# Second layer's biases folded into its weights, with the weights centred on the chip during the first pass

## The edit

The second layer's normalised tensor gets 1 added to each feature (ScalarE's copy gets a bias of 1, VectorE's low part an added 1.0). The weights that it meets are centred: the mean over the 128 input features is subtracted from each column, and the bias divided by 128 is added to each entry. With features that sum to 128 the product then has the bias in it, and the 12 bias matmuls of q, k, v and the experts are gone; the one of the projection stays. The router's weights are centred too. The centring is done by unrounded float32 matmuls (`centred`) into banks L1, CB and Y in the head, ScalarE rounds the high parts out of these banks, VectorE subtracts the low parts. `late_parts` is gone; the stack of the projection's bias (512 columns, 1920 before) moves ahead in VectorE's order, and GpSimd sets the constants after `wup_low`. The load of samples 1 to 7 is issued behind the second layer's weights instead of before them.

```diff
@@ sync
-            sp.dma_start(xs[:, 1:B].rearrange("p b t d -> p (b t) d"), x_dram(x, 1, B - 1)).then_inc(s_x_in, 16)
             for dst, src in ((row, rows), (wqkv, w_qkv), (wex, w_ex), (wp1, w_p1), (wr1, w_r1), (wr2, w_r2)):
                 sp.dma_start(dst[:, :], src).then_inc(s_late_in, 16)
+            sp.dma_start(xs[:, 1:B].rearrange("p b t d -> p (b t) d"), x_dram(x, 1, B - 1)).then_inc(s_x_in, 16)
@@ tensor
...
                 if positive(c * E + k - 1):
                     pe.wait_ge(s_scaled, c * E + k - 1)
+                if c == 1 and k == 1:
+                    pe.wait_ge(s_l1_ready, 3)
...
                 o = QB[t % 2][:, 0:3 * C]
-                mm(o, ones_s[:, :], row_s[:, R_QKV:R_QKV + 3 * C], stop=False)
-                mm(o, xh1[:, s], wqkv_h[:, :], False, False)
+                mm(o, xh1[:, s], wqkv_h[:, :], True, False)
...
                 o = UP[n % 2][:, :]
-                mm(o, ones_s[:, :], row_s[:, R_EXP + half * 4 * C:R_EXP + (half + 1) * 4 * C], stop=False)
-                mm(o, xh1[:, s], wex_h[:, h], False, False)
+                mm(o, xh1[:, s], wex_h[:, h], True, False)
...
+            def centred(n):
+                if n == 0:
+                    pe.wait_ge(s_late_in, 16 * 6)
+                    pe.wait_ge(s_centre, 2)
+                    mm(L1[:, 0:3 * C], centre[:, :], wqkv[:, :], stop=False)
+                    mm(L1[:, 0:3 * C], share[:, :], row[:, R_QKV:R_QKV + 3 * C], start=False)
+                    mm(L1[:, 3 * C:3 * C + F1], centre[:, :], wr1[:, :]).then_inc(s_mean_ps, 1)
+                else:
+                    if n == 1:
+                        pe.wait_ge(s_scaled, E)
+                    if n == 2:
+                        pe.wait_ge(s_x1, 1)
+                    o = [CB, Y][n - 1][:, :]
+                    mm(o, centre[:, :], wex[:, (n - 1) * 4 * C:n * 4 * C], stop=False)
+                    mm(o, share[:, :], row[:, R_EXP + (n - 1) * 4 * C:R_EXP + n * 4 * C], start=False).then_inc(s_mean_ps, 1)
...
                 m_pT(0)
+                centred(0)
+                centred(1)
                 a_sT(1)
+                centred(2)
                 l_xT(0)
@@ scalar
-                identity(xh1[:, :], L0[:, :]).then_inc(s_xh1, 1)
+                identity(xh1[:, :], L0[:, :], bias=vec[:, V_UNIT:V_UNIT + 1]).then_inc(s_xh1, 1)
...
+            def centred_high(n):
+                act.wait_ge(s_mean_ps, n + 1)
+                if n == 0:
+                    identity(wqkv_h[:, :], L1[:, 0:3 * C])
+                    identity(wr1_h[:, :], L1[:, 3 * C:3 * C + F1]).then_inc(s_mean_high, 1)
+                else:
+                    identity(wex_h[:, (n - 1) * 4 * C:n * 4 * C], [CB, Y][n - 1][:, :]).then_inc(s_mean_high, 1)
...
                 a_oh(1)
+                centred_high(0)
+                centred_high(1)
                 a_sTb(1)
+                centred_high(2)
                 l_xh(0)
@@ vector
-                v.tensor_tensor(xl1[:, :], L0[:, :], xh1[:, :].bitcast(F32), ALU.subtract).then_inc(s_xl1, 1)
+                v.scalar_tensor_tensor(xl1[:, :], L0[:, :], 1.0, xh1[:, :].bitcast(F32), ALU.add, ALU.subtract).then_inc(s_xl1, 1)
...
-            def late_parts():
-                dve.wait_ge(s_late_in, 16 * 6)
-                stack(row_s[0:2, :], row_r, row, cst[0:2, C_M2:C_M2 + 1])
-                v.memset(vv[:, :, C:C + 1], 1.0)
-                v.memset(hT[F1:F1 + 1, :], 1.0)
-                split(wqkv_h, wqkv_l, wqkv)
-                split(wr1_h, wr1_l, wr1)
-                split(wex_h, wex_l, wex).then_inc(s_l1_ready, 1)
+            def row_parts():
+                dve.wait_ge(s_late_in, 16 * 6)
+                dve.wait_ge(s_late_zero, 2)
+                stack(row_s[0:2, :], row_r, row[:, R_PROJ:NROW], cst[0:2, C_M2:C_M2 + 1])
+            def centred_low(n):
+                dve.wait_ge(s_mean_high, n + 1)
...
                 a_aggr(1)
+                row_parts()
                 m_scale(0, 1)
...
                 m_scale(0, 8)
-                late_parts()
                 m_pT(0)
...
                 l_norm(0)
+                centred_low(0)
+                centred_low(1)
+                centred_low(2)
                 l_xl(0)
@@ gpsimd
-                g.memset(row_s[:, :].bitcast(F32), 0.0).then_inc(s_rows_zero, 1)
+                g.memset(combT[:, :].bitcast(F32), 0.0).then_inc(s_rows_zero, 1)
...
+            def late_constants():
+                pool.wait_ge(s_proj_in, 16 * 4)
+                g.tensor_scalar(centre[:, :], ident, 1.0 / C, 1.0, ALU.subtract, ALU.mult).then_inc(s_centre, 1)
+                g.memset(share[:, :], 0.5 / C).then_inc(s_centre, 1)
...
+                g.memset(row_s[:, :].bitcast(F32), 0.0)
+                g.memset(vv[:, :, C:C + 1], 1.0).then_inc(s_late_zero, 1)
...
                 wup_low()
+                late_constants()
```

More of the change, by code:

```diff
@@ L37 @@
 NCONST = C_ONE + 128
-V_UP, V_PR, V_PROJ, V_SHD, V_B1 = 0, EX, EX + 1, EX + 2, EX + 3
-NVEC = EX + 4
+V_UP, V_PR, V_PROJ, V_SHD, V_B1, V_UNIT = 0, EX, EX + 1, EX + 2, EX + 3, EX + 4
+NVEC = EX + 5
 R_QKV, R_EXP, R_PROJ = 0, 3 * C, 3 * C + E * C
@@ L58, in build_program @@
         row = sb("row", [2, NROW])
-        row_r = sb("row_r", [2, NROW], FR)
-        row_s = sb("row_s", [P, NROW], FR)
+        row_r = sb("row_r", [2, T], FR)
+        row_s = sb("row_s", [P, T], FR)
         bdn = sb("bdn", [3 * E, C])
@@ L77, in build_program @@
         mhalf = sb("mhalf", [P, NT])
+        centre, share = sb("centre", [P, P]), sb("share", [2, P])
         xs = sb("xs", [P, B, NT, C])
@@ L154, in build_program @@
         s_l1_ready = sem("s_l1_ready")
+        s_centre = sem("s_centre")
+        s_mean_ps = sem("s_mean_ps")
+        s_mean_high = sem("s_mean_high")
         s_consts_ready = sem("s_consts_ready")
@@ L157, in build_program @@
         s_rows_zero = sem("s_rows_zero")
+        s_late_zero = sem("s_late_zero")
         s_bn0 = sem("s_bn0")
@@ L415, in l_hid @@
             def l_hid(c):
-                pe.wait_ge(s_l1_ready, 1)
+                pe.wait_ge(s_l1_ready, 3)
                 pe.wait_ge(s_xl1, c + 1)
@@ L484, in l_proj @@
                 pe.wait_ge(s_attT, c + 1)
-                mm(L1[:, :], ones_s[:, :], row_s[:, R_PROJ:R_PROJ + T], stop=False)
+                mm(L1[:, :], ones_s[:, :], row_s[:, :], stop=False)
                 for t in range(NT):
@@ L1235, in wdn_parts @@
                 split(wdn_h, wdn_l, wdn).then_inc(s_wdn_ready, 1)
-            def late_parts():
+            def row_parts():
                 dve.wait_ge(s_late_in, 16 * 6)
-                stack(row_s[0:2, :], row_r, row, cst[0:2, C_M2:C_M2 + 1])
-                v.memset(vv[:, :, C:C + 1], 1.0)
-                v.memset(hT[F1:F1 + 1, :], 1.0)
-                split(wqkv_h, wqkv_l, wqkv)
-                split(wr1_h, wr1_l, wr1)
-                split(wex_h, wex_l, wex).then_inc(s_l1_ready, 1)
+                dve.wait_ge(s_late_zero, 2)
+                stack(row_s[0:2, :], row_r, row[:, R_PROJ:NROW], cst[0:2, C_M2:C_M2 + 1])
+            def centred_low(n):
+                dve.wait_ge(s_mean_high, n + 1)
+                if n == 0:
+                    v.tensor_tensor(wqkv_l[:, :], L1[:, 0:3 * C], wqkv_h[:, :].bitcast(F32), ALU.subtract)
+                    v.tensor_tensor(wr1_l[:, :], L1[:, 3 * C:3 * C + F1], wr1_h[:, :].bitcast(F32), ALU.subtract).then_inc(s_l1_ready, 1)
+                else:
+                    h = slice((n - 1) * 4 * C, n * 4 * C)
+                    v.tensor_tensor(wex_l[:, h], [CB, Y][n - 1][:, :], wex_h[:, h].bitcast(F32), ALU.subtract).then_inc(s_l1_ready, 1)
             def head():
@@ L1512, in half_power @@
                     g.memset(rows_of[:, :], 0.0)
-                for rows_of in (sel_s, bdn_s, wsum_s, oh_s, combT):
+                for rows_of in (sel_s, bdn_s, wsum_s, oh_s):
                     g.memset(rows_of[:, :].bitcast(F32), 0.0)
-                g.memset(row_s[:, :].bitcast(F32), 0.0).then_inc(s_rows_zero, 1)
+                g.memset(combT[:, :].bitcast(F32), 0.0).then_inc(s_rows_zero, 1)
                 pool.wait_ge(s_memset_ready, 1)
+            def late_constants():
+                pool.wait_ge(s_proj_in, 16 * 4)
+                g.tensor_scalar(centre[:, :], ident, 1.0 / C, 1.0, ALU.subtract, ALU.mult).then_inc(s_centre, 1)
+                g.memset(share[:, :], 0.5 / C).then_inc(s_centre, 1)
+                pool.wait_ge(s_centre, 2)
+                g.memset(row_s[:, :].bitcast(F32), 0.0)
+                g.memset(vv[:, :, C:C + 1], 1.0).then_inc(s_late_zero, 1)
+                pool.wait_ge(s_late_zero, 1)
+                g.memset(hT[F1:F1 + 1, :], 1.0).then_inc(s_late_zero, 1)
+                pool.wait_ge(s_late_zero, 2)
             def wup_low():
@@ L1649 @@
     vecs[0:F1, V_B1] = a["L1_ffn_b1"]
+    vecs[:, V_UNIT] = 1.0
     rows1 = np.concatenate([a["L1_attn_bq"], a["L1_attn_bk"], a["L1_attn_bv"], a["L1_ffn_expert_b"].reshape(-1)]
```

## The program it belongs to

```python
xn = _layernorm(x)                      # (x - mean) / sqrt(var + eps): the 128 features of a token sum to zero
# attention (L1): softmax over 8 features per head on q and k, no token-by-token matrix
q, k, v = (xn @ W.T + b for W, b in ((Wq, bq), (Wk, bk), (Wv, bv)))
q, k = softmax(q), softmax(k)           # inside each of 16 heads
s = (q @ (k.T @ v) * D_inv + q) @ Wp.T + bp
# feed-forward (L1): a router picks one expert of eight
h = relu(xn @ W1 + b1)                  # 64 wide
sel = argmax(softmax(h @ W2 + b2))
g = silu(sum over e of (sel == e) * (xn @ expert_W[e] + expert_b[e]))
x = x + s * g
```

## Baseline

| stretch of the span, us | length | PE busy | DVE busy | ACT busy | POOL busy | granted TensorE clock |
|---|---|---|---|---|---|---|
| 12.0 to 36.5 (head) | 24.5 | 22.75 | 15.11 | 20.51 | 12.32 | 1.00 |
| 36.5 to 53.0 (head, late parts) | 16.5 | 7.88 | 13.78 | 5.90 | 7.02 | 0.82 |
| 53.0 to 94.0 | 41.0 | 39.65 | 29.96 | 22.89 | 26.84 | 0.95 |
| 176.0 to 217.0 (one iteration's length) | 41.0 | 39.50 | 31.78 | 24.18 | 30.30 | 1.00 |
| 320.0 to 352.0 (last sample alone) | 32.0 | 19.68 | 18.20 | 8.04 | 15.54 | 0.98 |

### Profiler output for the unedited kernel

One profiled execution on the slowest core, in us unless ns is written; L12 is line 12 of the kernel. 1 busy time (PEld: TensorE's weight loads), 2 busy tenths in 40 slices (PEclk: granted clock), 3 DMA queues, 4 the chain that ended last, 5 costly groups with the idle time before them and its releaser, 6 DMA issues.

```text
span 351.8 us, 5748 instructions
## 1 busy us (share of the span) xinstructions
PE 309.7 (88%) x1658; PEld 248.6 (71%) x1658; DVE 258.4 (73%) x810; ACT 192.9 (55%) x339; POOL 234.4 (67%) x287
## 2 busy tenths in 40 slices
PE   1889639999899989999899989999899989996972
PEld 0557428888688777888688777877788868874651
DVE  3647975688768986698768877698668875797682
ACT  3698516854478427953577427942685437821420
POOL 7239623388747986488657985498648975695194
PEclk9999967999999999999999999999999999999999
DMA  7900000000010001000000001000100001000011
GB/s 237 287 0 1 2 1 1 3 0 2 0 31 2 1 0 33 0 3 0 9 24 1 0 3 30 0 3 3 30 1 2 1 0 32 0 0 4 0 30 30
DMA packets 7284, 7.06 MB, mean 20 GB/s; under 512 B 812, under 2 KB 5828, under 8 KB 7254
## 3 DMA queue, kind: packets, MB, share of 16 engines
q1 hardware_dynamic: 7254, 6.71, 6.5%
HBM read 4.61 MB, written 2.10 MB: 19 GB/s over the span
## 4 chain that ended last, share of the span: by engine, by line
PE 47%; POOL 25%; DVE 10%; issue 10%; ACT 5%; POOLq 1%; DMA 0%; DVEq 0%; ACTq 0%
PE bank L293 43%; POOL sum L1491 8%; POOL sum L1496 7%; PE bank L303 4%; DVE xn L961 3%; POOL rs L1436 2%; POOL act_l L1483 2%; POOL sel L1501 2%; ACT act_s L730 1%; DVE prod L1195 1%; ACT act_h L677 1%; DVE row_s L1217 1%; POOL ohw L1462 1%; DVE act_c L1060 1%; POOL comb L1468 1%
## 5 line engine op out<-in xcount | busy, mean ns | idle before, releaser
L1483 POOL TENSOR_TENSOR act_l<-act_c,act_h 128x512 fp32r<-128x512 f32 x64 | 83.8, 1322 | 45.2 <-ACT act_h L677 44.6
L1060 DVE TENSOR_TENSOR act_c<-act_s,bank 128x512 f32<-128x512 f32 x64 | 43.9, 686 | 24.3 <-PE bank L293 8.8
L730 ACT ACTIVATE act_s<-bank,vec 128x512 f32<-128x512 f32 x72 | 48.9, 689 | 16.8 <-PE bank L293 16.5
L1491 POOL TENSOR_TENSOR sum<-prod 128x512 f32<-128x512 f32 x32 | 41.0, 1283 | 12.5 <-DVE prod L1195 12.5
L293 PE MATMUL bank<-row_s,ones_s 128*128 128x512 f32 (+1 forms) x104 | 41.5, 399 | 8.5 <-DVE attT L1160 7.1
L677 ACT ACTIVATE act_h<-act_c 128x512 fp32r<-128x512 f32 x64 | 39.2, 623 | 16.5 <-PE bank L293 14.6
L1195 DVE TENSOR_TENSOR prod<-bank,mask 128x512 f32<-128x512 f32 x64 | 42.7, 678 | 0.7 <-PE bank L293 0.7
L293 PE MATMUL bank<-xh,wup_h 128*128 128x512 f32 x72 | 32.1, 446 | 0.9 <-ACT act_s L730 0.3
L293 PE MATMUL bank<-act_h,wdn_h 128*128 128x512 f32 x72 | 29.8, 414 | 3.3 <-POOL act_l L1483 3.3
L1496 POOL TENSOR_TENSOR sum<-sum 128x256 f32<-128x256 f32 x32 | 30.8, 961 | 2.5
L677 ACT ACTIVATE xh<-bank 128x512 fp32r<-128x512 f32 x16 | 9.5, 594 | 41.5 <-PE bank L303 41.5
(11 more groups left out here) (164 smaller groups left out, 759.9 us busy)
## 6 DMA issues: line engine op xcount, KB each, us to landing
out<-xs SPq DMA_DIRECT2D x8, 256.0 KB, 2.3
wup<-w_up SPq DMA_DIRECT2D x1, 576.0 KB, 3.8
wdn<-w_dn SPq DMA_DIRECT2D x1, 576.0 KB
wex<-w_ex SPq DMA_DIRECT2D x1, 512.0 KB
cst<-consts SPq DMA_DIRECT2D x1, 281.5 KB, 2.9
xs<-x SPq DMA_DIRECT2D x1, 256.0 KB, 2.8
wqkv<-w_qkv SPq DMA_DIRECT2D x1, 192.0 KB
wpj<-w_pj SPq DMA_DIRECT2D x1, 64.0 KB, 2.6
```

The lines of the kernel that those rows point to most:

```text
L730: nc.scalar.activation(act_s[k][:, :], UP[k % 2][:, :], ACT.Silu, bias=vec[:, V_UP + e:V_UP + e + 1]).then_inc(s_silu, 1)
L1060: v.tensor_tensor(act_c[k % NC][:, :], act_s[k][:, :], CB[:, :], ALU.mult).then_inc(s_scaled, 1)
L1483: g.tensor_tensor(act_l[k % NR][:, :], src[:, :], act_h[k % NR][:, :].bitcast(F32), ALU.subtract).then_inc(s_act_l, 1)
L1491: g.tensor_tensor(sum4[b][:, :, :], prod[b][:, 0], prod[b][:, 1], ALU.add).then_inc(s_sum4, 1)
```

## On the chip

The kernel now needs 2.8% less time.

The changed kernel takes 345.94 us (median of 4 runs, 343.81 to 346.40) where the kernel before took 356.73 us beside it: the ratio is 0.9718, with a 95% interval of 0.9666 to 0.9769. It is faster by 2.8%, inside the predicted range.

What follows compares the result with a forecast made beforehand. PE was taken to bound the first half of each middle iteration, POOL the rest. Seven passes 9.5 us, last sample 0.6 and head 2.5 summed to 12.6 us, so 343.4 us, with 336 to 350 in 8 cases of 10.

Steps and rivals of the forecast that it cites:

- mostly the early ones count: Middle iterations: PE time shed ahead of POOL's stretch (q, k, v, two or three experts) comes off; inside it, mostly not returned.
- The gain of a step: Middle iterations: of 2.6 us of PE shed per sample, 1.2 to 1.5 us of an iteration should come off.
- The head: Head with first iteration's clock: late parts leave the chain, centring takes time but keeps PE busy; net gain about 2.5 us.
- the estimate: Head: centring of 2880 float32 columns takes about 5.9 us at full clock, against idle times of 2.94 and 1.43 us.
- the late parts' removal: Head: `m_pT` starts 1.1 us sooner, not 7, as ScalarE's gate ends at 43.74 us; centring takes back most.
- the clock: End of head and first iteration: centring keeps PE busy where its clock fell; mean granted clock 0.95, worth 2 us.
- The end: Last pass and last sample: a full iteration's gain of 1.2 to 1.5 us or a little more, plus 0.6 us.
- the seventh pass: Last of seven passes, each gaining 1.2 to 1.5 us and a little more; together about 9.5 us.
- the last sample alone: Last sample, after the seven passes: another 0.6 us gained.

## Afterwards

### Why the prediction was right, and where its terms were off

The forecast was 343.4 us, 12.6 us below the 355.97 us known then, with 336 to 350; measured were 345.94 us against 356.73 us, 10.8 us less.

**The main cause is the work that TensorE no longer does ahead of the stretch of a step in which GpSimd sets the pace.** With all 12 bias matmuls of each sample put back into the changed kernel it took 352.87 us beside 354.0 us of the kernel before, a ratio of 0.9966 where the change alone had 0.9718; the pitch of the pipeline's steps went from 37.78 back to 38.96 us (38.86 before the change).

**That mostly the early ones count was right.** The prediction held that GpSimd sets the pace of a step from the low part of the last expert (of the first layer) on, so that what TensorE sheds behind that point is mostly not returned. With the five late bias matmuls of a sample put back alone the pitch was 38.05 us and the time 346.05 us; with the seven early ones alone 38.92 us and 353.69 us.

**The gain of a step was put too high.** 1.2 to 1.5 us were forecast and 1.08 us came: 0.82 ahead of GpSimd's stretch and 0.33 inside it, where the third of GpSimd's sums no longer waits 0.25 us for its product, less 0.08 elsewhere. By the pitch of 0.23 us for 512 columns and 0.18 us for 384 TensorE sheds 2.6 us in a step; its waits for other engines grew by 1.2 us, and some 0.3 us are not placed. An isolated gap of N/2.4 + 2.5 ns at the full clock, 216 ns for 512 columns, is what the Trainium skill gives ("TensorE: Matmul & The Clock Gate", section "Back-to-back issue gap"); the trace here has 0.23 us, a little more, and not the 131 ns that the same section gives for a stream of weight loads and matmuls.

**The head was right in sum and in kind.** 2.5 us were forecast; the end of the first step came 4.06 us sooner, and without the 1.08 us of the step that is 3.0 us. (With all 12 bias matmuls put back, the way from the transposes of the gated product, near the end of the head, to that point took 48.41 us and not 47.24 us, so about 1.1 us of the 4.06 are the step's.) The centring took the 5.9 us of the estimate, and of the late parts' removal, which brought the transposes ahead of it forward by 1.3 us, 0.4 us were left. The rest is the clock: fillers that do nothing, put into the same idle times of the kernel before, brought that point 2.57 us forward and held the granted clock at 1.00, where it had been at 0.50. In the Trainium skill ("TensorE: Matmul & The Clock Gate", section "Part 1: The HAM clock gate (the "warmup" mystery)") the reduced rate is the default and activity lifts it; these two traces agree. The centring isn't a sure hold on the clock, though: in two of the six traces that contain it the clock fell at its end or just behind it.

**The end was the step that failed.** The prediction gave the seventh pass the full gain of a step, some 1.4 us, and the last sample alone 0.6 us more. Instead the way from GpSimd's last addition for the sixth sample to that for the eighth took 60.17 us, before 57.89 us: 2.28 us were lost. Up to the first transposes of the last sample 0.78 us were gained, though TensorE now waits 3.55 us for the last normalisation (2.37 before). Behind them 3.06 us were lost, where the granted clock is at half: it falls from 2.4 to 1.2 GHz between 309 and 310 us and is back at about 323 us, and those transposes take 1.12 us instead of 0.66 us. The profiled runs whose end ran at the full clock took 57.4 to 57.95 us for it, those with a fall there 59.5 to 63.2 us. That the longer wait makes the clock fall was not shown: in the kernel before with fillers in the head the wait was 2.36 us, as it had been, the clock fell behind it too, and the end took 60.61 us; and 2.8 us of filler work in the wait of the changed kernel only put the fall off. So the loss may be chance of the execution rather than a cost of the change. Even at the full clock little was to be had: 57.43 us with the late matmuls put back, 57.89 us before.

So the profiled executions differ by 6.5 (six steps) + 3.0 - 2.3 = 7.2 us. The forecast of 12.6 us came nearer to the 10.8 us between the medians than its terms deserve: the sum had the end with the wrong sign and the step too large, and the medians hold some luck of the clock. Two variants of the changed kernel without any of the bias matmuls put back (the load order undone; a filler near the end) came to ratios of 0.974 and 0.9747 beside other runs of the kernel before, so by the medians the gain is 2.5 to 2.8%.

**The load order, part of the change, did nothing that can be measured:** with it alone undone, the kernel took 346.54 us beside 355.31 us of the kernel before, a ratio of 0.9740 (0.9718 with the new order).

### What to carry to other kernels

Before work is taken from the busiest engine, find in each step the point from which another engine sets the pace, and count only what lies ahead of it; seven of twelve matmuls were worth the whole 1.08 us here. Idle time on TensorE isn't always free: a change that fills it can gain by the clock alone (2.57 us at the first mark here). A fall of the clock costs about as much (2.72 us between two traces of the same old end), but it came with the old end as well as with the new, so one trace can't put it down to a change. Read the granted clock stretch by stretch in both traces before a difference is put down to the work.

### What the hardware showed that was not expected

The granted clock also fell with TensorE busy. In the run with the five late bias matmuls of a sample put back it did so at the end of the centring (windows of 1 us, PE (TensorE) busy first, the clock behind POOL):

```profile
49.00:50.00 1.00, 1.00 (x3) 0.29 (x2) 1.00 (x4) 0.66 (x2) 0.72 (x4) 1.00 0.06 16
50.00:51.00 1.00, 1.00 (x3) 0.27 (x2) 0.93 (x3) 0.16 (x1) 0.15 (x1) 0.82 0.00 0
51.00:52.00 1.00, 1.00 (x8) 0.93 (x8) 0.53 (x1) 0.55 (x2) 0.00 (x0) 0.50 0.00 0
```

With the old order of the loads it fell there too, and is at 0.50 from 52 us. The changed kernel's own trace has 1.00 there with the same matmuls, and so have three others. And a filler in the tail only moved the fall from between 309 and 310 us to about 317 us. What makes the clock fall in these places is left open; idle time alone does not tell it.

The float32 matmuls that add the bias share run over 2 partitions and cost as much as those over 128: 1.05 us from start to start for 512 columns (47.68 to 48.73 us) against 1.01 us (46.67 to 47.68 us).

ScalarE began to round the first layer's weights anywhere from 7.81 to 9.98 us: 7.81, 7.94 and 9.76 us with the old order of the loads behind them, 8.45 to 9.98 us with the new. Their load is issued at 3.15 to 3.17 us in every trace.
